# Another order of a unit's pieces in four attentions, on PE and ACT

## The diff under test

In loop step `u` PE now turns the first two pieces of unit `u - 1` ahead of the outputs of unit `u - 2`; values 0 and 1 follow as a pair, then turnings 2 and 3, then the projection (with the routing in attention 3), then values 2 and 3. ACT copies the outputs between its second and third eviction; before, it copied them ahead of the first. Semaphores, operations and buffers are the same.

```diff
+                def outputs(u):
+                    if l == 3 and u >= PAIR_AT:
+                        take_pair_and_outputs(u - PAIR_AT, u - 2)
+                    elif u >= 2:
+                        take_outputs(u - 2)
+
                 def turned(u):
                     n = wb + u
 
                     wait_reuse(act, pv_ready, n)
                     for c in range(4):
+                        if c == 2:
+                            outputs(u + 1)
                         act.wait_ge(p_turned, 4 * n + c + 1)
...
                 for u in range(UNITS + 2):
-                    if l == 3 and u >= PAIR_AT:
-                        take_pair_and_outputs(u - PAIR_AT, u - 2)
-                    elif u >= 2:
-                        take_outputs(u - 2)
                     if 1 <= u <= UNITS:
                         turned(u - 1)
+                    elif u > UNITS:
+                        outputs(u)
...
                     if u >= UNITS:
                         keep_clock(psS[0], 5)
+                    if 1 <= u <= UNITS:
+                        turn(u - 1, 0)
+                        turn(u - 1, 1)
                     if u >= 2:
                         turn_outputs(u - 2)
                     if l == 3 and u >= PAIR_AT:
                         turn_pair(u - PAIR_AT)
                     if 1 <= u <= UNITS:
-                        turn(u - 1, 0)
-                        turn(u - 1, 1)
                         values(u - 1, 0)
+                        values(u - 1, 1)
                         turn(u - 1, 2)
+                        turn(u - 1, 3)
                     if u >= 2:
                         project(u - 2)
...
                     if 1 <= u <= UNITS:
-                        values(u - 1, 1)
-                        turn(u - 1, 3)
                         values(u - 1, 2)
                         values(u - 1, 3)
```

## What the kernel has to compute

```python
qh = (q @ Wq.T + bq).reshape(B, L, H, E)
kh = (k @ Wk.T + bk).reshape(B, S, H, E)
vh = (v @ Wv.T + bv).reshape(B, S, H, E)
scores = jnp.einsum('blhe,bshe->bhls', qh, kh)
scores = scores * tau[:, None, None, :] + delta[:, None, None, :]
a = jax.nn.softmax(scale * scores, axis=-1)
out = jnp.einsum('bhls,bshd->blhd', a, vh).reshape(B, L, D)
return out @ Wo.T + bo
...
x = x + _L0_xcond_ref(_layernorm(x), ctx_1024, ctx_1024, ...)
```

## Baseline

| | before |
|---|---|
| time, median of 3 runs | 1070.1 us (1067.58 to 1072.5) |
| profiled execution | 1067.45 us |
| its span | 1065.6 us |
| granted TensorE clock, mean | 0.958 |
| PE busy | 948.7 us (89%) |
| DVE busy | 747.9 us (70%) |
| ACT busy | 587.3 us (55%) |
| POOL busy | 382.7 us (36%) |

### One profiled run, no edit

How to read it: one execution, slowest core, us unless ns; L and a number is a source line. 1 busy time by engine, 2 the same in 40 slices (tenths; PEclk the granted TensorE clock), 3 DMA queues, 4 the chain that set the end, 5 groups by cost and what they waited for, 6 DMA issues and landing times. The chain is left out here.

```text
span 1065.6 us, 32323 instructions
## 1 busy us (share of the span) xinstructions
PE 948.7 (89%) x12722; PEld 717.7 (67%) x12722; DVE 747.9 (70%) x1725; ACT 587.3 (55%) x1200; POOL 382.7 (36%) x423
## 2 busy tenths in 40 slices
PE   6899998898989998999996989989888999888997
PEld 4477774465767764777764767678754777766997
DVE  4688885467688846888868766555567888855664
ACT  5666666644555656666656754234475665441554
POOL 5234412235343211433301005735562335533554
PEclk9999999989799999999999889999989999886999
DMA  8399990000000000000020010122220112111221
GB/s 255 117 333 333 308 246 3 3 7 4 2 3 3 2 2 1 2 2 3 3 95 1 1 40 28 43 63 76 63 86 5 38 35 59 41 63 46 62 65 39
DMA packets 73695, 68.83 MB, mean 65 GB/s; under 512 B 7565, under 2 KB 68944, under 8 KB 73552
## 3 DMA queue, kind: packets, MB, share of 16 engines
q1 hardware_dynamic: 68336, 57.60, 18.7%
q0 software_dynamic: 4544, 8.94, 2.6%
q10 hardware_dynamic: 672, 0.27, 0.1%
HBM read 22.36 MB, written 44.67 MB: 63 GB/s over the span
## 5 line engine op out<-in xcount | busy, mean ns | idle before, releaser
L1678 ACT ACTIVATE P_t<-ps_pt 128x512 f32<-128x512 f32 x256 | 146.4, 596 | 143.3 <-PE ps_pt L2004 135.8
L2018 PE MATMUL psT<-VB,P_t 128*64 128x18 f32 x4096 | 168.1, 215 | 30.4 <-ACT P_t L1678 21.9
L2018 PEld LDWEIGHTS psT<-VB,P_t 128*64 128x64 f32 x4096 | 142.6, 139 | 69.8 <-ACT P_t L1678 50.7
L983 DVE TENSOR_REDUCE mx<-ps_sc 128x16 f32<-128x1024 f32 x128 | 150.0, 1214 | 16.9 <-PE ps_sc L1992 16.9
L2004 PE MATMUL ps_pt<-cst,work 128*128 128x128 f32 x1024 | 155.8, 287 | 0.0
L994 DVE TENSOR_TENSOR work<-ps_sc,mx 128x1024 f32<-128x1024 f32 x128 | 150.1, 1213 | 0.0
L1647 ACT ACTIVATE work<-work 128x1024 f32<-128x1024 f32 x128 | 128.3, 1048 | 25.8 <-DVE work L994 25.4
L2004 PEld LDWEIGHTS ps_pt<-cst,work 128*128 128x128 f32 x1024 | 116.2, 145 | 5.4 <-ACT work L1647 1.5
L646 POOL TENSOR_TENSOR kbh<-KT,cst 128x512 f32<-128x512 f32 x64 | 65.3, 1041 | 142.9 <-PE ps_sc L1992 107.7
L646 POOL TENSOR_TENSOR rt<-KT,cst 128x512 f32<-128x512 f32 x64 | 65.5, 1045 | 120.4 <-PE ps_sc L1992 120.3
L2342 PE MATMUL ps_sc<-kbh,KT 128*128 128x128 f32 x624 | 85.7, 280 | 1.7 <-DVE kbh L1525 0.6
(11 more groups left out here) (341 smaller groups left out, 1747.6 us busy)
## 6 DMA issues: line engine op xcount, KB each, us to landing
xs_dram<-slots SPq DMA_DIRECT2D x1, 17292.0 KB, 120.0
xs_dram<-slots SPq DMA_DIRECT2D x1, 17160.0 KB, 58.7
work<-xs_dram SPq DMA_DIRECT2D x39, 65.5 KB
work<-xs_dram SPq DMA_DIRECT2D x39, 65.0 KB
VB<-L_ffn_W1b_in SPq DMA_DIRECT2D x8, 258.0 KB
ctxT<-ctxT_in SPq DMA_DIRECT2D x4, 512.0 KB, 7.0
x_rows<-x_in SPq DMA_DIRECT2D x4, 512.0 KB, 9.3
QT<-ys_dram SPq DMA_DIRECT2D x4, 512.0 KB, 5.5
```

The costliest lines, as they stand in the source:

```text
L983: v.tensor_reduce(mx4[:, :, HPR * t:HPR * t + HPR], sc[:, :, HPR * t:HPR * t + HPR], AX.X, ALU.max).then_inc(max_ready, 1)
L1678: act.activation(P_t[:, 512 * c:512 * c + 512], ps_pt[:, 512 * (c % 2):512 * (c % 2) + 512], ACT.Copy).then_inc(p_evac, 1)
L2018: mm = pe.matmul(psT[64 * b:64 * b + 64, 144 * t + 18 * g:144 * t + 18 * g + 18], P_t[:, at:at + 64], VB[:, UNIT * u + 2 * t + b, g, :, :] ...
```

## On the chip

Faster: a run takes 3.6% less time than it did.

The changed kernel takes 1029.74 us in the median (1026.35 to 1033.84, 9 runs), the kernel before 1069.61 us over 10 runs. The ratio of the fast runs is 0.9642, with a 95% interval of 0.9606 to 0.9678; 0.0358 of 1069.61 us is 38.3 us, and the two medians differ by 39.9 us.

The account below looks back on a forecast made before the run. PE sets a unit's end, with DVE capping the gain below 1.06 us. Sum 16 x (0.6 + 0.6 + 0.65 + 0.25) = 33.6 us, less each attention's first unit about 31 us: 1039 us, range 1029 to 1056.

Parts of the forecast that it names:

- 1.15 us of waits on PE in a unit: Attentions 0 and 2: PE waits 0.39, 0.55 and 0.21 us per unit; 0.6 us expected back, a unit of 6.5 us.
- The 0.39 us behind the scores: PE's wait for DVE ahead of the turned outputs; claimed to go with the first two turnings placed ahead of them.
- The waits for evictions: PE's 0.55 us ahead of first values, partly filled by turned outputs; 0.21 us ahead of last values, covered by the projection.
- the same gain for both: Attentions 0 and 2 run the same code, so each was taken to gain 0.6 us a unit.
- the projection's wait for DVE's mixing: Attention 1: PE waits 0.50 us ahead of the projection; the later projection hides it, for 0.65 us a unit.
- that cap: Attention 1: DVE idles 1.11 us a unit, but the mixing stays in DVE's chain, so 0.65 us was taken.
- half of the units did wait, as taken: Attention 3: routing fills DVE; half the units taken to gain 0.5 us, 0.25 us in the mean.
- The feared loss: ACT's output copy between evictions leaves both value pairs waiting; 64 units lose 0.15 us each, 1080 us; slower: chance 0.04.

## Review

### Why the prediction was right, and where its steps were off

**The main cause.** The kernel became 38.3 us faster because PE's new order puts other work where PE had waited, and spares it one round between turnings and values in each unit. The change acts in four attentions, 0 to 3, of 16 units each. In attention 2, where PE sets the pace, a unit takes 6.36 us where it took 7.11. Kernels that each moved one thing split the 0.75 us: 0.22 us from the turned outputs behind the first two turnings, 0.29 us from the projection behind the fourth turning, 0.24 us from values and turnings in pairs. In attention 1 a unit takes 6.80 us where it took 7.65, and the projection's new place alone does that. All the difference lies in the four attentions: over 15 units each they became 2.5, 13.3, 11.6 and 7.1 us shorter, 34.5 us together, against 33.8 us between the two profiled spans. The medians differ by 39.9 us: the profiled execution after lies 4 us above its median, the one before 2 us below.

**What the forecast said.** It gave 1039 us, in a range of 1029 to 1056, from 1.15 us of waits on PE in a unit, of which 0.6 us would go. The direction was right and the time lies in the range, 0.7 us above its lower end. Part of that is luck: attention 0 gained 6.5 us less than was taken, the other three 2.6 to 3.3 us more each, and within a unit two errors went opposite ways.

**The 0.39 us behind the scores did not go.** The forecast took them for PE's wait for DVE ahead of the turned outputs. After the change the turnings stand there, and their weight loads wait 0.39 us too, now put down to ACT's exponentials. With the outputs' move alone it was 0.38 us. So the wait belongs to the scores ahead of it, not to what follows. The trace of the kernel before already showed that it was not DVE's:

```profile
107.27 1.12 PE L1992 MATMUL ps_sc<-rt,QT 32*64 32x256 f32 x32
107.45 0.42 DVE L1007 TENSOR_TENSOR logit<-psT,rden 128x256 f32<-128x256 f32 x1
...
108.35 0.41 PE L2029 MATMUL psY<-cst,logit 128*128 128x128 f32 x2
```

DVE's division ended at 107.87 us, 0.45 us ahead of the load at 108.32 that was said to wait for it. By the profile, which models these ends, the scores' matmuls ran until 108.39, so PE's matmuls show no gap: the forecast counted as a wait on PE a time in which PE still worked on the scores. The releaser that the profile names is only the event that came last, and with another operation in that place the name changed while the time stayed. The Trainium skill, TensorEngine Tiling (Array Packing), section Key Properties, says of small tiles: "Changing tiling mode (not just tile) drains the TensorE". The traces agree as far as this goes: the idle time of the weight loads stands where PE goes from the scores' 32-row weights to 128-row weights, whatever they are for. They do not tell a drain from loads that had merely run ahead of the scores' longer matmuls.

**The waits for evictions went as forecast.** The first fell from 0.55 to 0.33 us, since evictions start earlier and the turned outputs fill a part; the last, 0.21 us, is covered by the projection.

**The pairing was not priced.** The forecast counted waits alone, and left the change of PE between turnings and values out. With turning 2 put back between values 0 and 1 in the changed kernel, and the waits for evictions as short as in it, a unit of attention 2 takes 6.60 us and not 6.36: 0.24 us. This and 0.08 us more in the projection's step come to 0.32 us, against the 0.39 us that stayed; with the 0.22 and 0.21 us of the two evictions they make the 0.75. So 0.6 us came out near 0.75 by two errors of opposite sign.

**Attention 0 was counted like attention 2, and gained 2.5 us, not about 9.** The forecast took the same gain for both because they run the same code, and that step failed. Beside attention 0 run two fills of DRAM, 34 MB, with 292 GB/s moved in the mean, and PE stops for 0.3 to 1.3 us in places with no wait in the code. With the fills taken away from it, attention 0 took 95.1 us, exactly as attention 2. With the fills beside the first half of attention 2, the units there took up to 7.77 us, and 6.36 us from the fills' end on. In the kernel before, the same fills cost nothing that shows: its units took 7.11 us with and without them.

What PE lacked in these stops is its instructions. In attention 0 the stops stand 124 or 125 weight loads and as many matmuls apart, or twice that; with the waits between them this is 255 to 257 instructions, or 512. Ten stops that were compared with the kernel without fills there end 1.3 to 1.7 us after a packet on the instruction queue has landed. Without the fills, packets landed 4.2 us or more ahead of the same loads. The Trainium skill, Runtime: NRT & Kernel Launch, section Instruction fetch mechanics, says that an engine's instructions come over its own DMA queue in blocks of 16 KiB, 256 instructions each; the trace agrees, with 1.69 MB in 103 packets on one instruction queue, 16.4 KB each, and with the distance of the stops. Beside the fills a packet itself took 1.05 to 1.17 us, and elsewhere 0.88 to 1.46, so what comes late is its start. That it waits there for DMA engines that the fills keep busy is likely and not shown.

The longest unit of attention 0, 9.40 us, has one thing more: behind its stop of 1.35 us the granted clock was 0.50 (the 1.2 GHz level) from 116 to 118 us.

**Attention 1 gained 13.3 us, not about 10.** The forecast saw that the projection's wait for DVE's mixing would be hidden. The kernels with single moves show that this is all of it: a unit takes 7.65 us with the outputs moved and the projection in its old place, and 6.80 us as soon as the projection stands behind the fourth turning. The pairing adds nothing there, because DVE's reciprocal, which had waited 1.11 us in each unit, no longer waits and DVE sets the pace. The forecast named that cap but took 0.65 us where 0.85 us were to be had.

**Attention 3 gained 7.1 us, not 4.** Over its first ten units, with a granted clock of 1.00 in both, it went from 78.3 to 73.0 us, 0.53 us a unit where 0.25 was taken: half of the units did wait, as taken, but four of them by 1.0 to 1.5 us and not 0.5, which the one unit that was looked at did not show. Its last five units vary from kernel to kernel (52.7 us before, 51.0 to 51.9 in the three profiles with the changed order, 54.7 to 59.4 in the kernels that moved single pieces) with mean granted clocks of 0.71 to 0.84, so part of that stretch ran at the 1.2 GHz level. This moves totals by several us, and the share of the change in them is open.

**The feared loss did not come.** ACT's copy of the outputs between the evictions cost no time, as the eviction behind it still waits 1.05 us for PE.

### What to carry to other kernels

Before a wait on PE is counted as gain, ask whether it belongs to what follows or to what PE has just done: move another operation there in thought, and see whether it could start earlier. Place long work that needs nothing behind the last production of a chain whose answer PE waits for, and keep operations of the same weight shape together. When a stage gets shorter, look at what runs beside it: a transfer that had been free at the old pace can set the new one, here by delaying PE's own instructions.

### What was not expected of the hardware

- Large transfers slowed PE in code without a wait on them: at a DMA share of about 1.09, units of 6.36 us became up to 7.8 us with a granted clock of 1.00, and up to 9.4 us where the clock fell too, while at 7.11 us a unit nothing of it had shown. The stops stood 255 to 257 instructions apart and ended 1.3 to 1.7 us after a packet of instructions had landed.
- One more round from turnings to values and back costs PE 0.24 us (6.60 against 6.36 us a unit), with no semaphore that was late.
- PE's weight loads stood idle for 0.38 to 0.39 us behind those of the scores before the next weights of 128 rows were loaded, in each of the five orders that ran, while the scores' matmuls still ran.
